# The last layers of a recommendation kernel, started while the last tile's history rows are still being weighted

**Profile.** One profiled execution on the slowest core, in us unless ns is written; L12 is line 12 of the kernel. 1 busy time (PEld: TensorE's weight loads), 2 busy tenths in 40 slices (PEclk: granted clock), 3 DMA queues, 4 the chain that ended last, 5 costly groups with the idle time before them and its releaser, 6 DMA issues.

```text
span 1630.6 us, 22953 instructions
## 1 busy us (share of the span) xinstructions
PE 1421.3 (87%) x7680; PEld 784.2 (48%) x7680; DVE 857.2 (53%) x2118; ACT 399.8 (25%) x726; POOL 1208.6 (74%) x1269
## 2 busy tenths in 40 slices
PE   0599999989999998888989989898988989898868
PEld 0355555545545445554545545454544545454432
DVE  5744647463544646464464635446463644646443
ACT  3422213122212112221221222121122212212223
POOL 6877777777777777777777777777777777777772
PEclk9999999999999999999999999999999999999975
DMA  7411121211112121111212111121212112121121
GB/s 161 103 27 47 27 47 27 46 28 33 41 27 47 27 46 29 39 35 27 47 28 46 27 43 31 27 47 27 46 29 44 30 27 47 28 46 27 27 27 9
DMA packets 59523, 64.11 MB, mean 39 GB/s; under 512 B 33477, under 2 KB 33811, under 8 KB 59407
## 3 DMA queue, kind: packets, MB, share of 16 engines
q0 software_dynamic: 40448, 41.50, 14.7%
q1 hardware_dynamic: 16898, 12.98, 2.8%
q10 hardware_dynamic: 2062, 8.08, 1.9%
HBM read 62.36 MB, written 0.11 MB: 38 GB/s over the span
## 4 chain that ended last, share of the span: by engine, by line
POOL 56%; issue 24%; DMA 14%; PE 4%; DVE 1%; ACT 1%; POOLq 0%; DVEq 0%; ACTq 0%
POOL hist L332 54%; DMA hist<-in_L_rec_emb_seq_dram,idx 14%; POOL items L332 2%; PE grown L405 1%; DVE sums L875 1%; PE pre L525 1%; PE pre L526 1%; ACT pool L622 0%; PE sums L537 0%; PE turned L518 0%; DVE hist L725 0%; PE turned L519 0%; PE pre L440 0%; PE pre L442 0%; PE mid L449 0%
## 5 line engine op out<-in xcount | busy, mean ns | idle before, releaser
L332 POOL DMA_INDIRECT hist<-in_L_rec_emb_seq_dram,idx x1184 | 1132.0, 956 | 360.9 <-issue 333.7
L405 PE MATMUL grown<-pool,split 128*128 128x384 bf16 x4782 | 863.3, 330 | 39.7 <-DVE pool L778 39.6
L405 PEld LDWEIGHTS grown<-pool,split 128*128 128x128 bf16 x4782 | 461.6, 99 | 452.1 <-issue 158.1
L778 DVE TENSOR_SCALAR pool<-rel 128x768 bf16<-128x768 bf16 x800 | 389.8, 540 | 0.0
L902 DVE TENSOR_TENSOR prod_t<-turned,item_t 128x512 f32<-128x512 f32 x160 | 109.5, 688 | 399.5 <-ACT hist_t L647 398.7
L652 ACT ACTIVATE hidden<-pre 80x512 f32<-80x512 f32 x160 | 94.9, 593 | 619.5 <-DVE pre L910 619.5
L910 DVE TENSOR_TENSOR pre<-pre,item_part 80x512 f32<-80x512 f32 x160 | 110.8, 692 | 171.8 <-PE pre L442 171.8
L423 PE MATMUL turned<-ident,hist 128*128 128x128 f32 x592 | 100.4, 291 | 86.2 <-POOLq L360 75.6
L440 PE MATMUL pre<-hist_t,w_hist 128*80 128x512 f32 x320 | 163.7, 593 | 0.0
L442 PE MATMUL pre<-prod_t,w_raw 128*80 128x512 f32 x320 | 163.4, 592 | 0.0
L875 DVE SCALAR_TENSOR_TENSOR sums<-hist,weight,sums 128x128 f32<-128x128 f32 x608 | 159.7, 346 | 0.0
(11 more groups left out here) (110 smaller groups left out, 469.6 us busy)
## 6 DMA issues: line engine op xcount, KB each, us to landing
hist<-in_L_rec_emb_seq_dram,idx POOLq DMA_INDIRECT x1184, 2.4
keys<-key_rows SPq DMA_DIRECT2D x30, 384.0 KB, 4.4
hist<-in_L_rec_emb_seq_dram ACTq DMA_DIRECT2D x6, 672.0 KB
keys<-key_rows ACTq DMA_DIRECT2D x4, 384.0 KB, 7.2
hist<-in_L_rec_emb_seq_dram ACTq DMA_DIRECT2D x2, 728.0 KB
sparse_rows<-in_L_rec_emb_sparse_dram,idx_sparse POOLq DMA_INDIRECT x48, 3.4
raw<-in_r_seq_inputs_dram SPq DMA_DIRECT2D x1, 600.0 KB, 4.6
hist<-in_L_rec_emb_seq_dram ACTq DMA_DIRECT2D x6, 90.0 KB
```

Source lines behind the costliest of these rows:

```text
L332: gp.indirect_dma_start(rows, None, table, bass.IndirectOffsetOnAxis(ap=index, axis=0)).then_inc(landed, 16)
L405: last = nc.tensor.matmul(grown[n][:, 0:MC], split[n][:, c, k, :], hot[:, slot, n * MC:(n + 1) * MC], start=(c == 0 and k == 0), stop=(c = ...
L778: last = nc.vector.tensor_scalar(hot[:, slot, :], rel[half][:, :, 0:RC], float(c), None, ALU.is_equal)
```

**Starting point.**

- time, median of 3 runs: 1632.27 us (1632.15 to 1634.0)
- the profiled execution: 1632.64 us
- its span, first to last instruction: 1630.6 us
- PE busy: 1421.3 us (87%)
- POOL busy: 1208.6 us (74%)
- DVE busy: 857.2 us (53%)
- ACT busy: 399.8 us (25%)

**Reference program.**

```python
seq_embed  = concat([emb_seq[i][seq_inputs[:, :, i]] for i in range(2)])   # B x 40 x 128
item_embed = concat([emb_seq[i][item_inputs[:, i]] for i in range(2)])     # B x 128
q    = broadcast(item_embed)
info = concat([q, seq_embed, q - seq_embed, q * seq_embed])
h = sigmoid(info @ att_W1 + att_b1)            # 80
h = sigmoid(h @ att_W2 + att_b2)               # 40
logits = where(mask, (h @ att_Wf + att_bf)[..., 0], NEG_INF)
att = softmax(logits)
user_info = einsum('bl,bld->bd', att, seq_embed)                           # weighted rows
other = concat([dense_inputs] + [emb_sparse[i][sparse_inputs[:, i]] for i in range(3)])
x = batch_norm(concat([user_info, item_embed, other]))
x = prelu(x @ ffn_W1 + ffn_b1, ffn_a1)         # 80
x = prelu(x @ ffn_W2 + ffn_b2, ffn_a2)         # 40
return sigmoid(x @ out_W + out_b)              # B x 1
```

**Modification.** In a short description: the last layers of the first seven pairs run beside the weighted rows of the last tile, and its user row is turned between pairs two and three. In the code, PE waits, behind the loop, only until the last tile's masked logits are there (`softmax_step`), and then works on pairs. The user row of the last tile is turned behind pair 2 (`USER_AT`), and its matmuls stand behind pair 3. The turned sparse rows go to the second PSUM buffer `turned`, and the output layer goes to the second buffer `pre1` in place of `sums`, where the last tile's rows are still being added up. On ACT, the two steps for the user row stand behind the scores of pairs 1 and 2, and the loop is written out. On DVE, the first PReLU of pair 0 stands between the two halves of the last tile's weighted rows; everything else of the pairs stands behind the user row, and that loop is written out too. The first PReLU waits for the parts of its own two tiles instead of all parts.

```diff
+    USER_AT = 2
...
-            turn_user(TILES - 1)
-            part_of(TILES - 1, 1)
-            pe.wait_ge(part_ready, TILES)
-
             def turn_sparse(p):
                 pe.wait_ge(sparse_landed[p], 2 * 16 * NS)
                 for h in range(2):
                     rows = sparse_rows[:, 2 * p + h, :]
-                    nc.tensor.transpose(turned[0][:, h * P:(h + 1) * P], rows[:, 0:2 * E], ident[:, :])
+                    nc.tensor.transpose(turned[1][:, h * P:(h + 1) * P], rows[:, 0:2 * E], ident[:, :])
...
-                nc.tensor.matmul(sums[0:1, 0:W], ow[:, :], y2[:, :], start=True, stop=True).then_inc(score_done, 1)
+                nc.tensor.matmul(pre1[1][0:1, 0:W], ow[:, :], y2[:, :], start=True, stop=True).then_inc(score_done, 1)
...
+            pe.wait_ge(softmax_step, TILES * 2)
             for p in range(PAIRS):
                 turn_sparse(p)
                 if p > 0:
@@
                 ffn1(p)
                 if p > 0:
                     output(p - 1)
+                if p == USER_AT:
+                    turn_user(TILES - 1)
+                if p == USER_AT + 1:
+                    part_of(TILES - 1, 1)
             ffn2(PAIRS - 1)
             output(PAIRS - 1)
@@ scalar
             weigh(TILES - 1)
-            final_user(TILES - 1, 1)
-            final_part(TILES - 1)
...
-            copy_sparse(0)
-            with act.Fori(1, PAIRS) as p:
+            for p in range(PAIRS):
                 copy_sparse(p)
-                add_bias2(p - 1)
-                score_of(p - 1)
+                if p > 0:
+                    add_bias2(p - 1)
+                    score_of(p - 1)
+                if p == USER_AT:
+                    final_user(TILES - 1, 1)
+                if p == USER_AT + 1:
+                    final_part(TILES - 1)
@@ vector
-            for step in range(len(ROWS_AT)):
-                add_rows(TILES - 1, 1, step)
-
             def prelu1(p):
                 dve.wait_ge(ffn1_done, p + 1)
-                nc.vector.tensor_tensor(z1[:, :], pre1[0][0:H1, 0:W], part[:, bass.ds(p * W, W)], ALU.add).then_inc(z1_step, 1)
+                dve.wait_ge(part_ready, 2 * p + 2)
+                nc.vector.tensor_tensor(z1[:, :], pre1[0][0:H1, 0:W], part[:, p * W:(p + 1) * W], ALU.add).then_inc(z1_step, 1)
...
-            dve.wait_ge(part_ready, TILES)
-            prelu1(0)
-            with dve.Fori(1, PAIRS) as p:
+            for step in range(len(ROWS_AT)):
+                add_rows(TILES - 1, 1, step)
+                if step > 0:
+                    prelu2(step - 1)
+                prelu1(step)
+            for p in range(len(ROWS_AT), PAIRS):
                 prelu2(p - 1)
                 prelu1(p)
             prelu2(PAIRS - 1)
```

More of the change, by code:

```diff
@@ L517, in turn_sparse @@
                     rows = sparse_rows[:, 2 * p + h, :]
-                    nc.tensor.transpose(turned[0][:, h * P:(h + 1) * P], rows[:, 0:2 * E], ident[:, :])
-                    last = nc.tensor.transpose(turned[0][0:SPARSE_B[1], W + h * P:W + (h + 1) * P], rows[:, 2 * E:NS * E],
+                    nc.tensor.transpose(turned[1][:, h * P:(h + 1) * P], rows[:, 0:2 * E], ident[:, :])
+                    last = nc.tensor.transpose(turned[1][0:SPARSE_B[1], W + h * P:W + (h + 1) * P], rows[:, 2 * E:NS * E],
                                                ident[:, :])
@@ L700, in copy_sparse @@
                 k = SPARSE_B[1]
-                normalised(x_sparse[:, 0, :], 3, turned[0][:, 0:W])
-                normalised(x_sparse[0:k, 1, :], 4, turned[0][0:k, W:2 * W]).then_inc(sparse_copied, 1)
+                normalised(x_sparse[:, 0, :], 3, turned[1][:, 0:W])
+                normalised(x_sparse[0:k, 1, :], 4, turned[1][0:k, W:2 * W]).then_inc(sparse_copied, 1)
             def add_bias2(p):
@@ L708, in score_of @@
             def score_of(p):
-                wait(act, score_done, p + 1)
-                nc.scalar.activation(score[:, bass.ds(p * W, W)], sums[0:1, 0:W], ACT.Sigmoid, bias=ob[:, :])\
+                act.wait_ge(score_done, p + 1)
+                nc.scalar.activation(score[:, p * W:(p + 1) * W], pre1[1][0:1, 0:W], ACT.Sigmoid, bias=ob[:, :])\
                     .then_inc(score_ready, 1)
-            copy_sparse(0)
-            with act.Fori(1, PAIRS) as p:
+            for p in range(PAIRS):
                 copy_sparse(p)
-                add_bias2(p - 1)
-                score_of(p - 1)
+                if p > 0:
[5 more added lines that the diff above has]
+                    final_part(TILES - 1)
             add_bias2(PAIRS - 1)
```

**After the run.** Change in run time: -0.55%.

| | before | changed |
|---|---|---|
| time, median of 5 runs | 1633.3 us (1632.15 to 1635.11) | 1624.47 us (1623.36 to 1625.66) |
| profiled execution, its span | 1632.64, 1630.6 | 1623.54, 1621.5 |

The ratio is 0.9945, 95% interval 0.993 to 0.9959: 8.8 us faster between the medians, where 8.0 was the sum. Two more runs of the kernel before moved its median from 1632.27 to 1633.3; both kernels' runs scatter by 2 to 3 us. The two profiled executions lie 9.1 apart, and the timelines account for all of it.

The account below looks back on a forecast made before the run. The prediction took the serial end after the loop, then PE's circle of 5.30 us a pair, as the bound. 10.22 less 2.24 gave 7.98 us off the profiled execution, hence 1624.3 us (88%), range 1622.9 to 1626.6.

Parts of the forecast that it names:

- the sum: Whole end after the loop: 10.22 gained less 2.24 paid, 7.98 us, taken off the profiled span as 8.0.
- The start of pair 2: After the loop, PE turns pair 2 at 1582.13 instead of 1592.35: 10.22 us gained.
- PReLU one: On DVE, pair 0's first PReLU between the weighted rows: 1.37 us, 1.43 with a gap, making the user row later.
- PReLU two with its joins: On DVE behind the user row, pair 0's second PReLU: 0.96 us, 1.00 with a gap; PE's output matmul waits for it.
- The user row in the pairs: On PE, its transpose (0.24) and six matmuls (2.00) add 2.24 us to the circle; ACT's two instructions cost nothing.
- Other edits: Buffer moves cost nothing, DVE's accumulation at most 0.5 us either way, written-out loops nothing, 0.3 either way.
- Clock: PE's granted clock stays at 0.50 (1.2 GHz) from pair 2 on, so all durations there are kept.
- rival A: PE's clock comes back to 1.00 in the pairs, 3.29 us each, gathers then bind: 16.8 us less, 1615.5; 5%.
- B: All seven pairs run beside the weighted rows, pair 7 starts as its rows land: 14.2 us less, 1618; 2%.
- C: In the pairs, ACT's user-row step and PE's matmuls miss each other: 5.30 us more, 1629.6, no measurable change; 3%.
- D: DVE waits before pair 0's first PReLU amid the weighted rows: slower, 1661 us if pair 0 needed the last gather; 2%.
- the bounds: For the whole end, a gain between 6.4 and 8.6 us, giving 1623.7 to 1625.9 us.

Follow-up runs that it names:

- The late pair: Changed kernel, but PE turns pair 0 only when the gathers of pair 3 have landed as well: 1629.55 us, ratio 0.9979 to before.
- the one piece: Changed kernel with DVE's weighted rows uncut, all rows and the user row ahead of pair 0's first PReLU: 1626.82 us, ratio 0.9964 to before.
- the five pieces: Changed kernel with DVE's weighted rows cut in five, PReLUs between, user row turned one pair later: 1620.0 us, ratio 0.9924 to before.
- the first fill: Changed kernel with unneeded matmuls in PE's waits (12, 12 and 26), none from pair 2 on: 1618.22 us, ratio 0.9905 to before.

**Why the prediction was right, step by step.**

*The start of pair 2.* Predicted 10.22 sooner, measured 10.61 (10.87 less the 0.26 of the loop). The order of waits was as described: DVE not idle ahead of PReLU one, PE standing at pair 0's output until 1580.54, pair 2 behind it. The terms were a little too large: PReLU one 1.25 instead of 1.43 and PReLU two with its joins 0.78 instead of 1.00, since its first instruction overlaps the user row's end. The late pair shows that a delay ahead of the first of these steps reaches pair 2 almost whole: 5.93 of waiting, pair 2 turned 5.75 later; the one piece and the five pieces show that where PReLUs stand in DVE's list sets pair 2.

*The user row in the pairs.* Predicted 2.24, measured 1.95: the transpose cost 0.21 instead of 0.24, and the six matmuls cost 1.74 in the circle, not the 2.00 of their row, whose end overlaps the next turn. ACT's two steps were covered, as costed.

*Other edits.* No cost predicted, 0.3 either way for the loops; the loops gave 0.2 at most. The accumulations kept 0.26 each beside the others' work (4.74 over 18, 5.25 over 20).

*Clock.* 0.50 from pair 0's first layer on (its transposes still took 0.33 and 0.27 at 1.00), so 0.50 in all that the sum used, and rival A did not happen. But why it didn't was only half seen: I argued from the kernel before that this mix runs at 0.50, where with the waits filled pairs 2 to 5 ran it at 1.00. Being begun at 1.00 is not enough: so was pair 0 in the changed kernel, and the clock fell in the 2.35 us in which PE stood behind its transposes. The Trainium skill ("TensorE: Matmul & The Clock Gate", Part 1) has half rate as the default, which sustained activity releases. The kernel with five pieces and added matmuls agrees with it, 0.66 in 1580 to 1590 and 1.00 after that, and so does the first fill as far as it goes: there the clock had not fallen by pair 2. The pairs of the kernel before, busy 9.90 of 10 us and still at 0.50, do not, and there the measurement decides. That pairs which did not raise the clock kept it at 1.00 for some 16 us is this case's own measurement.

*The other rivals.* A's price was a little low: at 1.00 a first-layer step of 256 columns took 0.59 from start to start, not 0.51 at most, and a pair 3.47, not 3.29. B did not happen, as DVE's list says: pairs 0 and 1 lie beside the rows, and these only in part, not the seven of the short description. Nor did C: ACT's and PE's steps did not miss each other. D did not either, though its mechanism works.

*The sum.* 8.0 against 8.8 between medians and 9.1 between the profiled executions. The 1.1 of the latter: 0.4 in the start of pair 2, 0.3 in the user row, 0.2 in the last pair, 0.26 by the loop. That the forecast of 1624.3 lies only 0.2 from the measured 1624.47 is partly luck: the gain was some 0.9 larger than the sum, and the median of before, from which the sum was taken off, rose by 1.0. The step from the bounds 1623.7 to 1625.9 to the stated range 1622.9 to 1626.6 does not follow from the scatter named for it, 0.1 under and 1.7 over the median, which would give 1623.6 to 1627.6; the result lies in each of them.

**What to carry to other kernels.**

In a chain of in-order engines, read where the one wait stands that holds another engine's list, and count what is queued behind it: here a single PReLU at the end of DVE's row work held PE for 3.5 us, and cutting the rows into five pieces gave 4.4 us, half of what the whole change gave. Work that is moved into a wait gains only as much as it lets the next instruction on the path start sooner. After a gain, look again at what is late next: here it was the landing of the sparse gathers, which had 6 us to spare in the changed kernel and set the end once the pairs ran at 1.00.

**What was not expected of the hardware.**

TensorE's granted clock depended on what came before, not only on the work itself: the pairs ran at 0.50 for 46 us in the kernel before (first pair at 1582.31, end 1628.80), of which PE was busy 9.90 of 10 us in 1600 to 1610, and at 1.00 for some 16 us (1582.3 to 1598.6) with the same instructions when unneeded matmuls had filled PE's waits until then. With four added matmuls a pair the clock rose from 0.50 to 1.00 within the pairs (near 1587.8 in the kernel with five pieces and added matmuls). Each of these was seen in one profiled execution, and how long the pairs alone can hold 1.00 is not known.
